# First layer's output projection of groups 1 to 3 as three products of halves in place of float32 products

**Trace summary.** One profiled execution on the slowest core, in us unless ns is written; L12 is line 12 of the kernel. 1 busy time (PEld: TensorE's weight loads), 2 busy tenths in 40 slices (PEclk: granted clock), 3 DMA queues, 4 the chain that ended last, 5 costly groups with the idle time before them and its releaser, 6 DMA issues.

```text
span 327.1 us, 6180 instructions; the slowest of 8 cores (322.7 to 327.1 us)
## 1 busy us (share of the span) xinstructions
PE 296.8 (91%) x2199; PEld 254.1 (78%) x2208; DVE 221.3 (68%) x398; ACT 199.5 (61%) x486; POOL 186.0 (57%) x194
## 2 busy tenths in 40 slices
PE   6899979979989999998989986989999999888991
PEld 6766867858868888887878985877988987677880
DVE  1769872324397997634587989798697777687372
ACT  3575756649945757544466646766966847773460
POOL 0300274694185787994056529878955746885142
PEclk9999998979999999999999999999999999999996
DMA  5965259900503000004762320421101001000000
GB/s 148 269 193 131 67 131 294 279 5 2 115 9 105 20 16 0 2 3 142 245 151 84 61 94 32 95 68 37 30 0 66 1 1 66 0 2 2 2 0 32
DMA packets 13886, 24.53 MB, mean 75 GB/s; under 512 B 1952, under 2 KB 9248, under 8 KB 13728
## 3 DMA queue, kind: packets, MB, share of 16 engines
q1 hardware_dynamic: 13856, 24.14, 26.4%
HBM read 22.04 MB, written 0.26 MB: 68 GB/s over the span
## 4 chain that ended last, share of the span: by engine, by line
PE 57%; DVE 21%; issue 8%; POOL 6%; ACT 5%; DMA 2%; SPq 0%; POOLq 0%; DVEq 0%; ACTq 0%
PE ps L944 51%; PE ps L1081 3%; DVE negm L1767 2%; DMA xraw<-in_xT 2%; POOL ql L869 1%; PE ps L1272 1%; DVE w1l L1907 1%; DVE ftmp L1846 1%; DVE ql L2012 1%; DVE p L1994 1%; DVE fm L2034 1%; PE ps L1296 1%; DVE oT L1788 1%; DVE fs L2032 1%; POOL fhl L579 1%
## 5 line engine op out<-in xcount | busy, mean ns | idle before, releaser
L1767 DVE TENSOR_REDUCE negm<-ps 128x2 f32<-128x1024 f32 (+3 forms) x32 | 26.2, 820 | 36.0 <-PE ps L944 36.0
L861 POOL TENSOR_TENSOR swp<-swp,sinq 64x1024 f32<-64x1024 f32 x6 | 14.5, 2415 | 37.9 <-DVE qf L1829 23.9
L1447 ACT ACTIVATE E<-ps,negm 128x512 f32<-128x512 f32 (+3 forms) x64 | 33.2, 530 | 2.2 <-DVE negm L1767 1.8
L944 PE MATMUL ps<-kTh,qh 128*128 128x256 f32 (+2 forms) x64 | 24.0, 376 | 2.8 <-POOL ql L869 2.8
L944 PE MATMUL ps<-pT,c 128*64 128x128 f32 x320 | 21.2, 278 | 2.6 <-DVE oT L1788 2.6
L1081 PE MATMUL ps<-ident,E 128*128 128x128 f32 x160 | 23.4, 279 | 0.0
L944 PE MATMUL ps<-v,pT 128*128 128x256 f32 x96 | 23.4, 379 | 0.0
L869 POOL TENSOR_TENSOR ql<-qf,qh 128x1024 fp32r<-128x1024 f32 x6 | 14.2, 2364 | 15.6 <-ACT qh L1465 15.6
L944 PEld LDWEIGHTS ps<-pT,c 128*64 128x64 f32 x320 | 17.6, 138 | 5.6 <-issue 5.2
L579 POOL TENSOR_TENSOR fhl<-fhf,fhh 128x512 fp32r<-128x512 f32 x10 | 12.8, 1278 | 14.7 <-ACT fhh L648 14.7
L944 PE MATMUL ps<-kTh,ql 128*128 128x256 f32 (+2 forms) x64 | 20.9, 327 | 0.0
(11 more groups left out here) (256 smaller groups left out, 992.5 us busy)
## 6 DMA issues: line engine op xcount, KB each, us to landing
raw<-in_w1qkv SPq DMA_DIRECT2D x16, 256.0 KB, 3.5
wraw<-in_ffn SPq DMA_DIRECT2D x3, 1024.0 KB, 12.1
wraw<-in_ffn SPq DMA_DIRECT2D x1, 3072.0 KB, 13.1
rawqn<-in_w0qn SPq DMA_DIRECT2D x4, 512.0 KB, 4.7
rawo<-in_w0o SPq DMA_DIRECT2D x4, 512.0 KB, 5.8
wo<-in_w1o SPq DMA_DIRECT2D x4, 512.0 KB, 5.4
swp<-qf SPq DMA_DIRECT2D x12, 128.0 KB, 3.3
rawpe<-in_w0pe SPq DMA_DIRECT2D x4, 256.0 KB, 4.5
```

The lines of the kernel that those rows point to most:

```text
L861: nc.gpsimd.tensor_tensor(w_, w_, sinq[64:128, :].unsqueeze(1).broadcast_to([64, 2, S]), ALU.mult).then_inc(s_rope_mul, 1)
L944: return nc.tensor.matmul(o, l, rr, start=start, stop=stop)
L1447: last = nc.scalar.activation(E0[:, n % 2, j, 0:kw(i)], o[:, 0:kw(i)], ACT.Exp, bias=negm[:, n % 4, j:j + 1], accum_out=lsum[:, n % 8, j:j ...
L1767: nc.vector.tensor_reduce(negm[:, n % 4, :], o[:, :, 0:kw(unit0(n)[1])], axis=AX.X, op=ALU.max, negate=True).then_inc(a0.negmax, 1)
```

**Old kernel.**

| what | value |
|---|---|
| time, median of 3 runs | 327.57 us (327.49 to 329.12) |
| profiled execution: own time | 328.94 us |
| profiled execution: span | 327.1 us |
| PE busy | 296.8 us (91%) |
| DVE busy | 221.3 us (68%) |
| ACT busy | 199.5 us (61%) |
| POOL busy | 186.0 us (57%) |
| 88 to 125 us: PE busy / DVE busy | 35.89 / 32.73 us of 37 |
| 125 to 148 us: PE busy / DVE busy | 22.73 / 12.08 us of 23 |

**Task.**

```python
q = _rmsnorm(hidden_states @ Wqa, q_a_ln_w) @ Wqb
ckv = hidden_states @ Wkva
kv = _rmsnorm(compressed_kv, kv_a_ln_w) @ Wkvb
...
attn = softmax(where(causal, -inf, einsum('bhqd,bhkd->bhqk', query, key) * scale))
out = jnp.einsum('bhqk,bhkd->bhqd', attn, v)
return out.reshape(bsz, q_len, NH * D_V) @ Wo
```

**Change tried.** Groups 1 to 3 (quads 2 to 7) multiply `oT0` and `wvo` as three products of fp32r halves: high by high, high by low, low by high. ScalarE writes the high half of `oT0` (`o_high0`) and VectorE the low half (`o_low0`); for `wvo` ScalarE writes the high half in place of float32, VectorE the low one (`wvo_low`). Group 3 shares group 1's weight tiles. Group 0 keeps float32.

```diff
             def oproj0(q):
                 g = q // 2
                 pe.wait_ge(a0.ocopy, q + 1)
-                pe.wait_ge(a0.wv, g + 1)
+                pe.wait_ge(a0.wv, 2 * g + 1)
+                if g:
+                    pe.wait_ge(a0.osplit, 2 * q - 2)
...
-                        last = mm(ps[:, out_bank0(q), bass.ts(low, D)], oT0[:, 2 * pair + 1 - low], wvo[g][:, pair], pair == 0, pair == 1)
+                        o, at = ps[:, out_bank0(q), bass.ts(low, D)], 2 * pair + 1 - low
+                        if g:
+                            last = three(o, oTh0[:, at], oTl0[:, at], wvo[g][:, pair], wvol[g][:, pair], pair == 0, pair == 1)
+                        else:
+                            last = mm(o, oT0[:, at], wvo[g][:, pair], pair == 0, pair == 1)
...
                     if n - 1 in FOLD_V_AT0:
-                        pe.wait_ge(a0.wv, FOLD_V_AT0[n - 1] + 1)
+                        pe.wait_ge(a0.wv, 2 * FOLD_V_AT0[n - 1] + 1)
...
+            def o_high0(q):
+                act.wait_ge(a0.ocopy, q + 1)
+                act.wait_ge(a0.proj_out, q)
+                nc.scalar.activation(oTh0[:], oT0[:], ACT.Copy).then_inc(a0.osplit, 1)
...
+                if quad_due(n, 8) is not None and quad_due(n, 8) >= 2:
+                    o_high0(quad_due(n, 8))
...
             probs_copy0(UNITS0 - 2)
+            o_high0(QUADS0 - 2)
             probs_copy0(UNITS0 - 1)
             inverses_copy0(QUADS0 - 1)
+            o_high0(QUADS0 - 1)
             normalize(act, f0, PRE, 0)
...
+            def o_low0(q):
+                dve.wait_ge(a0.osplit, 2 * q - 3)
+                nc.vector.tensor_tensor(oTl0[:], oT0[:], r(oTh0[:]), ALU.subtract).then_inc(a0.osplit, 1)
+
+            def wvo_low(g, bank):
+                dve.wait_ge(a0.wv, 2 * g)
+                if g == 3:
+                    dve.wait_ge(a0.proj_out, 4)
+                nc.vector.scalar_tensor_tensor(wvol[g][:], ps[:, bank, :].rearrange("p (a n) -> p a n", a=2), kvln[:, 0:1], r(wvo[g][:]),
+                                               ALU.mult, ALU.subtract).then_inc(a0.wv, 1)
...
+                if quad_due(n, 8) is not None and quad_due(n, 8) >= 2:
+                    o_low0(quad_due(n, 8))
+                if n in FOLD_V_AT0:
+                    wvo_low(FOLD_V_AT0[n], 5)
                 if n == SUMS_SLOT0:
                     ffn_scales0()
                 if n in TERNARY_AT0:
...
             probs_copy0(UNITS0 - 2)
+            o_low0(QUADS0 - 2)
             inverse0(QUADS0 - 1)
             y_added0(QUADS0 - 2)
             dve.wait_ge(a0.yacc, QUADS0 - 1)
             stats(dve, f0, PRE, 0)
             o_scaled0(QUADS0 - 1)
+            o_low0(QUADS0 - 1)
             normalize_second(dve, f0, PRE, 0)
             x_low(dve, f0, 0)
```

More of the change, by code:

```diff
@@ L291, in build @@
         ftmp = sb("a0", "ftmp", [P, 2, PIECE], BF16)
-        fjunk = sb("a0", "fjunk", [P, NG, PIECE], BF16)
         wqh = [sb("a0", f"wqh{n}", [P, 2, HG0, P], F32R) for n in range(2)]
         wql = [sb("a0", f"wql{n}", [P, 2, HG0, P], F32R) for n in range(2)]
-        wvo = [sb("a0", f"wvo{g}", [P, 2, D], F32) for g in range(NG)]
+        wvo = [sb("a0", "wvo0", [P, 2, D], F32)] + [sb("a0", f"wvo{n}", [P, 2, D], F32R) for n in range(1, 3)]
+        wvol = [None] + [sb("a0", f"wvol{n}", [P, 2, D], F32R) for n in range(1, 3)]
+        wvo.append(wvo[1])
+        wvol.append(wvol[1])
         where["pro"] = where["a0"]
@@ L300, in build @@
         oT0 = sb("a0", "oT0", [P, 4, P], F32)
+        where["junk"] = where["a0"]
+        oTh0 = sb("a0", "oTh0", [P, 4, P], F32R)
+        oTl0 = sb("a0", "oTl0", [P, 4, P], F32R)
+        fjunk = sb("junk", "fjunk", [P, NG, PIECE], BF16)
         rl0 = sb("a0", "rl0", [P, 4, 2], F32)
@@ L410, in __init__ @@
                     a.pcopyv = sem("a0_second_probs_copied_by_vector")
+                    a.osplit = sem("a0_o_high_and_low_steps")
                     a.inverse = sem("a0_sums_inverted")
@@ L1413, in wvo_scaled @@
                 act.wait_ge(a0.vfold, g + 1)
+                if g == 3:
+                    act.wait_ge(a0.proj_out, 4)
                 nc.scalar.activation(wvo[g][:], ps[:, bank, :].rearrange("p (a n) -> p a n", a=2), ACT.Copy,
```

**Outcome.** Slower: a run takes 2.7% more time than it did.

The changed kernel took 336.57 us (median of 4 runs, 335.12 to 339.00) against 328.35 us for four runs of the kernel before. One of those four was disturbed (362.79 us) and is not in the ratio; the other three have a median of 327.57 us. The ratio is 1.027, with a 95% interval of 1.018 to 1.035: slower by about 9 us, four times what was forecast. A ratio given in this document has its own estimate and can differ a little from the quotient of the two medians. The profiled execution of the changed kernel was the quickest of its four, 335.12 us with a span of 333.3 us on its slowest core, core 4. That of the kernel before took 328.94 us, so the two traces show 6.2 us of the 9.

What follows compares the result with a forecast made beforehand. TensorE was taken to bound the first layer, VectorE nearly level in the middle, VectorE and ScalarE deciding the passage to the feed-forward. 0.7 + 0.7 + 1.3 - 0.6 = +2.1 us gave 329.7 us, range 327.9 to 332.0 us.

Steps and rivals of the forecast that it cites:

- two main seats: Added waits in slots 20 to 24, 0.7 us, and at the passage to the feed-forward, 1.3 us.
- the price of the middle: Slots 20 to 24: two more VectorE operations, 1.4 us, ahead of its ternary work in the chain of waits, counted as 0.7 us.
- the hand-over: Before the feed-forward: high copy (0.60) and low subtraction (0.69) precede VectorE's half of the normalisation; transposes start 1.3 us later.
- wait at quad 6: Before the feed-forward: quad 6's split waits for ScalarE too and eats that quad's 0.12 us saving.
- The stall of slot 16: Slot 16: VectorE makes both low parts and TensorE's next use of bank 5 waits for the second, about 0.7 us.
- The saving: Projections on TensorE: twelve products take about 1.42 us instead of 1.54 us, 0.12 us in each of six quads, about 0.7 us.
- a way to a faster kernel: Middle stays TensorE's, fillers hide the hand-over, projections save 0.33 us a quad: 326.8 us; over 0.5% faster given 0.06.

**Why the prediction was wrong.**

**The direction and the two main seats were right, the size was not.** 329.7 us with a range to 332.0 us was forecast, 336.57 us was measured. The main cause of the measured outcome is that VectorE's nine new operations stand in the queues ahead of work that others wait for, and that TensorE, made to wait, then runs on some cores at the lower clock: with all of them left out, and the products of halves and ScalarE's copies kept, the kernel took 328.61 us, the same as the kernel before (ratio 1.001, 0.998 to 1.004).

**The step that failed is the price of the middle.** The forecast put two VectorE operations, 1.4 us, in front of the chain from slot 20 to 24 (three were added there: the low halves of slots 20 and 24 and the low weight of slot 22) and counted 0.7 us for them. The stretch from slot 20 to 26 grew by 4.4 us as median (19.78 to 24.22 us) and by 5.3 us between the slowest cores (22.4 to 27.7 us). Three things were priced at nothing. First, the low half of oT cannot start before ScalarE's high half, and on the slowest core ScalarE itself was waiting 2.42 us for GpSimd; VectorE idled 1.14 us behind it with ready work further back in its queue. Second, an operation of VectorE was taken at 0.69 us everywhere, though the trace before had the same ternary step at 0.75 and at 2.75 us. The shift made slot 21's compare miss the gap ahead of GpSimd's operation and take 2.64 instead of 0.43 us. Part of these 2.2 us comes back in the next slot: where the compare kept its gap, the stretch was 1.5 us shorter (23.38 against 24.94 us). Third, TensorE's clock, below. With group 1 back in float32, which removes the operations of slots 12, 16 and 20, the stretch took 19.97 us and the kernel 332.08 us; with only the order of the low half and the ternary rounding exchanged the stretch took 21.52 us.

**TensorE's clock was left out.** The forecast treated a wait as costing its own length. With waits of about 1 to 3 us the granted clock fell, on some of the cores, to 0.56 in the windows around and behind them, and products started 0.21 us apart instead of 0.12 us. In the middle it fell on six of eight cores. Against cores that kept the full clock through the same steps (22.14 or 24.94 us) it cost 2.7 us on the slowest core, 2.6 and twice 1.5 us on three others, and nothing on two; the other 2.4 to 2.6 us of the middle's loss stand at the full clock too. At the hand-over two of eight cores took 2.0 to 2.1 us longer than the rest: 0.5 us of it is their longer wait at quad 6 (1.08 against 0.55 us), and 1.5 us the clock, the same 1.5 us as on the three cores that dipped behind a wait of 0.55 us when the low half stood behind the ternary rounding (12.8 against 11.3 us). With three filler products in that wait all eight made the quad in 1.5 us. The time is the slowest core's, so a dip on a few cores counts in full.

**The hand-over was right in its mechanism.** The forecast was 1.3 us, by the high copy and the low subtraction ahead of VectorE's half of the normalisation; the hand-over grew by 1.7 us as median (9.61 to 11.29 us). TensorE idled 1.22 us there on every core, and moving the last quad's split behind the normalisation took 11.29 us back to 9.90 us on the cores where quad 6's own wait was 0.55 us. That wait was seen too, as eating the quad's saving of 0.12 us, but was larger: 0.55 us on six cores and 1.08 us on two, where GpSimd was in the way.

**The stall of slot 16 was misplaced.** 0.7 us was forecast for the low weight made in slot 16, whose bank TensorE needs next; the stall came for the low weight of slot 12, which the forecast did not count: TensorE idled 0.80 us in slot 13, and the step from slot 12 to 13 grew from a median of 4.50 us to 5.13 to 5.15 us on all eight. Behind slot 16 one core of eight waited, 0.78 us. Between slots 16 and 20 the cores spread too widely, 13.2 to 16.2 us over both kernels, to show 0.7 us.

**The saving was mis-sized, to the other side.** 0.12 us a quad was forecast, from twelve products at 0.12 us. The first of them holds TensorE 0.19 us, so the twelve took 1.50 us against 1.54 us. But the stretch from slot 26 to 31, with one quad in it and no new wait, shrank by 0.30 us on every core. Part of it lies outside the group: after float32 products the next group's first product holds TensorE 0.36 us, after products of halves 0.18 us. Times six this is 1.8 us at most, and too little to change the outcome. The forecast also named a way to a faster kernel, with 0.33 us saved a quad and 326.8 us at its end. It was nearer in this term; but 326.8 us does not follow from it, as six times 0.33 us off 327.57 us is 325.6 us, or 326.3 us with the 0.7 us of slot 16 kept.

With products of halves for group 2 alone the kernel took 328.21 us against 328.39 us (ratio 1.0002): none of the loss, and none of the gain that could be measured.

**What to carry to other kernels.**

Splitting an operand into halves moves work from TensorE to two in-order queues; before pricing it by its durations, look at what stands in those queues between the producer and the first one who waits, and follow the producer's own waits one engine further. Where the trace shows one and the same operation at two durations, find out what it collides with. Here the compare started only 0.1 us ahead of GpSimd's operation, so that a small shift of the schedule moved it into the collision. Follow such a shift over the next steps too: of the 2.2 us lost in one slot, part came back in the next. A wait on TensorE costs its length and then possibly the clock, and with eight cores the unlucky one sets the time. Cores of one trace that pass the same steps at different clocks show what the clock costs.

**What the runs showed of the hardware.**

- VectorE's 512-wide operations that read only SBUF, when they came while GpSimd was at an operation on q or on the wdn weight with two inputs from SBUF, ended after it: about 0.55 us after it with two inputs (1.75 us for a low half of 0.69 us, 2.75 us for a ternary step of 0.75 us), about 0.3 us with one (2.64 us for a compare of 0.43 us). Those that also read PSUM were not lengthened: 0.68 us for the addition to y, 0.73 us for a low weight.
- The granted clock of TensorE fell at idle times as short as 0.55 us after one of 1.39 us, but not on every core: with 0.55 us at quad 6 it fell on 3 of 18 cores, with 1.08 to 1.55 us on 8 of 14, and with the wait of 1.39 us alone on none of 24.
- Twelve products of halves, 256 wide, take 1.50 us and the eight float32 instructions they replace 1.54 us. The first product of the next group, 384 wide, holds TensorE 0.18 us behind the former and 0.36 us behind the latter.
